# Own small load on ScalarE's queue, smaller first loads, head scores in row groups of 32, new order lists

## The chip, the cores and the metric

The kernel runs on the 8 cores of one Trainium2 chip. Every core takes 8 of the 64 sequences and nothing is exchanged between cores. The time is the device time of the slowest core, in microseconds (us). Before the change the median of 3 runs is 227.14 us (227.02 to 227.16).

## The reference

Six sublayers follow one another on x (64 sequences of 64 rows of 256), each followed by adding x and a layer norm. Every one but the first and the fifth stays as it is:

```python
x = LN(x + attn_alibi(x, Wq, bq, Wk, bk, Wv, bv, Wo, bo, slopes))   # 16 heads of 16, bias -slope*|i-j|
x = LN(x + attn_wide(x, ctx, wq, wk, wv, wo))                       # one head of 256
x = LN(x + ffn_int8(x, W1, B1, W2, B2))                             # 256 -> 1024 -> 256
x = LN(x + attn_fourier(x, W_q, W_kv, W_o))
x = LN(x + attn_cross_int8(x, ctx, mask, wq, bq, wk, bk, wv, bv, wo, bo))   # 16 heads of 16
x = LN(x + moe(x, Wr, Wg, Wu, Wd, Sg, Su, Sd, Wsg))                 # 8 experts, all computed, best 2 kept
# scores of one head: q (64 x 16) times k (64 x 16) transposed
```

## The kernel before

A core holds its 512 rows as four tiles of 128 rows (two sequences each). Each sublayer is a phase (ALIBI, WIDE, FFN, FOURIER, CROSS, then ROUTING and EXPERTS), and each phase is cut into parts: a part is one engine's short run of instructions for one tile, with its semaphore waits ahead of it. Two more groups of parts, "prepare" and "split", turn weights into the forms that later phases use: "split" loads the expert weights in 32 slices of 200 KB, ScalarE makes the float16 high half and a scaled copy (L642, L643), GpSimd the low half (L648), and four staging buffers limit how far the loads run ahead, since SyncE waits at L636 for `w_lo_done`.

The order of the parts on each engine is written out: `DUE` (L81) gives each part's instances a due time in us, and `schedule` sorts an engine's parts by it. Due times fix the order and nothing else. Every engine works through its list in order, so a part that waits holds up all behind it. The DMAs of the list go out on SyncE's queue.

The first two heads phases share `heads_attention` (L671), run once with `cross=False` (ALIBI) and once with `cross=True` (CROSS). For one tile:

- TensorE part "qk" (L779): in ALIBI the query and key projections, 8 float32 matmuls, which the profile records as 16 passes; in CROSS the keys alone.
- VectorE part "keys" (L945): adds the bias and writes copies of the keys with masks on. The contraction of one matmul runs over a row group of 64 partitions, that is 4 heads, so there are HQ = 4 copies, in each of which only one head's rows are left. ALIBI: both column halves on VectorE. CROSS: one half on VectorE, the other on ScalarE as 4 activations (L871).
- ScalarE part "keys" (L875): the queries with bias, two activations; it waits for the last masked key.
- TensorE part "scores" (L738): 8 matmuls of 64 rows by 64 columns with 256 columns moving (4 heads by 64 keys), and one `scored` at the end.
- VectorE "biased" (L911) and "largest" (L917), GpSimd "shift" (L1002), ScalarE "exp" (L896), each in two halves; then TensorE "probs" (L792), ScalarE "probs" (L883), TensorE "weighed" (L836).
- TensorE "values" (L820), ScalarE "values" (L891): they wait for the masked keys and the queries.

```python
for c in range(KC):
    for rg in range(2):
        for bt in range(2):
            rows = slice(64 * rg, 64 * rg + 64)
            m = e.matmul(S[64 * bt:64 * bt + 64, rg, c * D:(c + 1) * D],
                         s.qt[rows, p, c, 64 * bt:64 * bt + 64],
                         s.kt[rows, c, :, 64 * bt:64 * bt + 64], start=True, stop=True)
m.then_inc(s.scored, 1)
```

At the start SyncE sends, in this order: `a0_qk` (query and key weights, 512 KB), the first two tiles of x turned (128 KB each), `a0_small` (238 KB: biases, masks, slopes, distances, identity), `a0_vo`, x, then `four` (1920 KB), `late` (1487 KB), the third tile, the first expert slice, `c0`, `ffn`, the fourth tile and three slices. GpSimd fills v_pairs, minus_half, ones and euler (L475 to L478) and TensorE waits for all four (`filled`) before 8 matmuls on ones (L1806), which only keep it busy. VectorE begins (`first_vector`, L485 to L488) with a wait for `a0_small`: two copies of a mask, a scaled bias, and the product of slopes and distances (`alibi`, 128x1024), which "biased" adds to the scores. The first "keys" part stands behind it. TensorE's list begins qk.0, values.0, scores.0, qk.1, fourier.0 (L567, products of Fourier weights, which wait for `four`), values.1, scores.1, fourier.1, qk.2, probs.0 (the number is the tile, for probs the half tile).

Of the kernel before, what the change touches and what calls it, by code (L numbers as in the profile page):

```python
# [22 lines left out]
HQ = 4  # L23
F1 = 1024
# [30 lines left out]
WARMING = 8  # L55
# [16 lines left out]
def landed(u, n=1):  # L72
# [20 lines left out]
    "gpsimd": {
        (ALIBI, "apply"): (39.9, 47.2, 54.6, 62.8),
        (WIDE, "apply"): (58, 64.4, 71.3, 81),
        (FFN, "apply"): (76.7, 86, 92.7, 102.8),
        (FOURIER, "apply"): (94.2, 106.2, 111.7, 123.6),
        (CROSS, "apply"): (123.1, 134.4, 155.6, 176.2),
        (EXPERTS, "apply"): (202.2, 205.8, 206.3, 212.7),
        (ALIBI, "rows"): (18.2, 29.1, 29.8, 33.6),  # L100
        (ALIBI, "shift"): (14.7, 17.2, 26.2, 28.1, 31.6, 32.6, 42.6, 43.6),
        (ALIBI, "rstd"): (38.2, 46.2, 53.6, 61.8),
        (WIDE, "rstd"): (57, 63.3, 70.1, 79.9),
        (FFN, "rows"): (66.7, 67.4, 73.2, 90.9),
        (FFN, "round"): (68.7, 77.2, 81.6, 89.8),
        (FFN, "rstd"): (75.7, 84.9, 91.6, 101.5),
        (FOURIER, "cross"): (89.3, 99.3, 106.7, 114),
        (FOURIER, "rstd"): (93.2, 104.2, 110.6, 122.2),
        (CROSS, "rows"): (96.3, 130.4, 144.3, 152.2),
        (CROSS, "shift"): (105.2, 107.1, 117.6, 118.9, 128.3, 129.4, 143.3, 145.9),  # L110
        (CROSS, "sum"): (119.9, 131.3, 151.5, 173.1),
        (CROSS, "rstd"): (121.4, 133.4, 153.8, 175.1),
        (ROUTING, "exp"): (126.5, 139.7, 160, 180.1),
        (EXPERTS, "rstd"): (181.9, 201.4, 205, 211.7),
        ("split", "low"): (30.5, 35.6, 36.5, 39, 40.4, 44.6, 47.7, 48.7, 51, 55.1, 58.5, 59.4, 64.9, 65.8, 73.8,
            74.8, 78.3, 86.5, 87.4, 88.3, 97, 97.9, 103.3, 112.2, 113.1, 134.9, 135.8, 141.5, 142.4, 145, 152.8,
            156.1),
    },
    "scalar": {
        (ALIBI, "keys"): (10.4, 16.6, 27.8, 38),  # L120
        (ALIBI, "values"): (12.2, 20.6, 31.6, 41.9),
        (ALIBI, "exp"): (21.4, 24.5, 27.3, 29.3, 32.7, 34, 43.7, 46.4),
        (ALIBI, "probs"): (25.5, 25.9, 31.1, 33.2, 41.4, 42.7, 50.8, 51.5),
        (ALIBI, "turned"): (29.8, 43.2, 49.4, 58.3),
        (WIDE, "x_turned"): (41.1, 48.3, 56, 64.3),
        (WIDE, "queries"): (44.2, 51.3, 58.8, 67.8),
        (WIDE, "exp"): (46.9, 53.9, 62.1, 74.1),
        (WIDE, "values"): (48.6, 54.3, 62.8, 75.1),
        (WIDE, "probs"): (52, 57.2, 63.6, 75),
        (FFN, "x_turned"): (62.6, 68.1, 74.5, 83.7),  # L130
        (FFN, "gelu"): (66, 71.2, 77.3, 86.5),
        (FFN, "turned_0"): (70.6, 79.4, 84.1, 91.8),
        (FFN, "turned_1"): (72.2, 81.3, 85.6, 93.2),
        (FOURIER, "x_turned"): (78.2, 87.5, 93.7, 103.8),
        (FOURIER, "square"): (80.9, 90, 97.1, 106.8),
        (FOURIER, "turned"): (88.3, 98.3, 104.5, 112.5),
        (CROSS, "turned"): (96.8, 109.1, 117.2, 127.5, 148.6, 171),
        (CROSS, "keys"): (100.4, 112.8, 122.2, 134.3),
        (CROSS, "values"): (107.3, 117.8, 130, 158),
        (CROSS, "exp"): (106.2, 108.2, 118.6, 120, 129.4, 130.8, 148.1, 148.9),  # L140
        (CROSS, "probs"): (109.5, 110.4, 120.5, 121.7, 132.9, 133.4, 156.9, 158.8),
        (ROUTING, "x_high"): (124.2, 136.4, 157.4, 178.1),
        (EXPERTS, "silu"): (126.7, 132.7, 134, 136.2, 136.9, 138.7, 139.7, 140.6, 142.4, 142.9, 144.6, 146.5,
# [8 lines left out]
        ("prepare", "heads_scales"): (44.5,),
        ("split", "high"): (23.7, 34.6, 35.4, 36.8, 38.5, 39.4, 40.3, 45, 49.9, 52.2, 53, 55.1, 60.1, 60.9,
            66.9, 68.3, 69.2, 78.5, 79.9, 81.8, 92.3, 94, 94.8, 95.7, 102.3, 110.8, 124.4, 137.1, 138.9, 141.6,
            143.1, 153.7),
    },
    "vector": {
        (ALIBI, "keys"): (8.9, 15.1, 26, 36.6),
        (ALIBI, "biased"): (13.2, 14.5, 21.5, 23, 29.6, 30.2, 39.9, 40.5),
        (ALIBI, "largest"): (13.9, 16.4, 25.4, 27.3, 30.8, 31.4, 41.8, 42.4),  # L160
        (ALIBI, "inverse"): (28.6, 39.3, 47.8, 54.9),
        (ALIBI, "outputs"): (28.9, 41.1, 48.1, 55.2),
        (ALIBI, "projected"): (32, 45, 52.1, 60.2),
        (ALIBI, "stats"): (32.5, 45.5, 52.5, 60.8),
        (ALIBI, "moments"): (37.9, 45.9, 53.3, 61.6),
        (ALIBI, "minus_mean"): (39.5, 46.4, 53.5, 62.3),
        (WIDE, "keys"): (44.6, 51.7, 59.3, 68.9),
# [28 lines left out]
        (FOURIER, "sum"): (91.5, 101.4, 108.8, 119.8),
        (FOURIER, "stats"): (92, 101.9, 109.5, 120.2),
        (FOURIER, "moments"): (92.4, 103.5, 110.4, 121),
        (FOURIER, "minus_mean"): (93.4, 104.3, 110.8, 121.2),
        (CROSS, "x_max"): (94.8, 106.9, 112.5, 124.2),  # L200
        (CROSS, "x_scale"): (95.3, 107.4, 113.8, 125.5),
        (CROSS, "x_inverse"): (95.7, 108, 114.8, 125.7),
# [468 lines left out]
def heads_attention(k, ph, cross):  # L671
# [49 lines left out]
    def tensor(e, part, t):  # L721
# [39 lines left out]
        if part == "qk":  # L761
# [10 lines left out]
            elif t == 0:  # L772
                e.wait_ge(k.loaded["a0_qk"], 16)
# [1136 lines left out]
```

## Time and profile before

| | |
|---|---|
| median of 3 runs | 227.14 us (227.02 to 227.16) |
| profiled execution, own time | 227.8 us |
| span of the slowest core (core 4), first to last instruction | 225.8 us |
| spans of the eight cores | 224.0 to 225.8 us |
| busy: TensorE, VectorE, ScalarE, GpSimd | 200.2, 154.8, 135.8, 105.7 us |
| TensorE instructions | 1721 matmul passes |
| data loaded per core | 17.23 MB |

A row of the timeline gives start, duration, engine, source line, operation, output<-input and count; in brackets stands how long the engine had been idle before it, and what released it. A row of a window gives for each engine the busy time and count, then TensorE's granted clock as a share of full speed (1.00 is 2.4 GHz, 0.50 is 1.2 GHz), the share in which the DMA engines were busy, and GB/s. PE is TensorE's matmuls, PEld its weight loads, DVE VectorE, ACT ScalarE, POOL GpSimd, SPq SyncE's queue.

### The profile page before, as it was taken

The page shows a single profiled execution, that of the slowest core. Times are in us where ns is not written, and L with a number is a line of the kernel's source. Part 1 is how long each engine was busy: PE and PEld are TensorE (multiplying, and loading weights), DVE is VectorE, ACT ScalarE, POOL GpSimd, SP SyncE. Part 2 cuts the span into 40 slices and gives each one's busy share as a digit, 9 for nine tenths or more (in the row PEclk, how much of TensorE's full clock was granted, in tenths as well). Part 3 has the DMA queues.
Part 4 walks back from the last instruction along what each step waited for, and adds up shares of the span by engine and source line. Part 5 has one row for each costly group of instructions (what it writes and reads, how often), then busy time and mean ns, then how long its engine had stood idle before and what let it go on. Part 6 is the DMA issues. An engine that isn't in the chain of part 4 may idle for free. (4 is left out here: it accounts for less than half of the span.)

```text
span 225.8 us, 4911 instructions; the slowest of 8 cores (224.0 to 225.8 us)
## 1 busy us (share of the span) xinstructions
PE 200.2 (89%) x1721; PEld 153.4 (68%) x1723; DVE 154.8 (69%) x480; ACT 135.8 (60%) x311; POOL 105.7 (47%) x156
## 2 busy tenths in 40 slices
PE   6589999999998787888797887999999999999990
PEld 6467878888877554555475656667877876867780
DVE  0418979976567979979989789587546665474522
ACT  2022569998889898486784799776753323434310
POOL 2004076777568594875844756575532034000232
PEclk9959999999999999999999999999999999999997
DMA  6999982643572031232104000210000000000010
GB/s 149 310 307 324 337 308 91 126 106 72 132 163 76 6 74 36 67 75 72 37 0 102 7 0 0 54 31 31 1 0 3 3 0 0 3 0 0 23 51 25
DMA packets 9880, 18.07 MB, mean 80 GB/s; under 512 B 1664, under 2 KB 8960, under 8 KB 9344
## 3 DMA queue, kind: packets, MB, share of 16 engines
q1 hardware_dynamic: 9856, 17.76, 28.1%
q8 instruction: 14, 0.23, 0.4%
q14 instruction: 10, 0.08, 0.1%
HBM read 17.23 MB, written 0.52 MB: 79 GB/s over the span
## 5 line engine op out<-in xcount | busy, mean ns | idle before, releaser
L1596 PE MATMUL ps<-w_hi,shared 128*128 128x352 f16 x192 | 42.0, 313 | 0.6 <-DVE shared L1659 0.6
L1632 ACT ACTIVATE ex_silu<-ps 128x176 f32<-128x176 f32 x48 | 15.1, 318 | 29.3 <-PE ps L1596 28.4
L648 POOL TENSOR_TENSOR w_lo<-w_staged,w_hi 128x400 f16<-128x400 f32 x32 | 30.7, 975 | 2.2 <-ACT w_staged L643 2.2
L1002 POOL TENSOR_TENSOR h_scores<-h_scores,h_row_max 128x512 f32<-128x512 f32 x16 | 16.6, 1044 | 29.3 <-DVE h_row_max L917 29.2
L1659 DVE SCALAR_TENSOR_TENSOR shared<-ex_silu,ex_coefs,ps 128x176 f32<-128x176 f32 x48 | 18.7, 394 | 14.2 <-ACT ex_silu L1632 13.7
L1623 PE MATMUL ps<-w_hi,shared 128*128 128x256 f16 (+1 forms) x136 | 25.2, 273 | 0.0
L1596 PEld LDWEIGHTS ps<-w_hi,shared 128*128 128x128 f16 x192 | 17.7, 98 | 8.8 <-issue 1.8
L1596 PE MATMUL ps<-w_lo,shared 128*128 128x352 f16 x96 | 22.1, 312 | 0.0
L1623 PE MATMUL ps<-w_lo,shared 128*128 128x256 f16 (+1 forms) x68 | 18.5, 272 | 0.0
L1671 DVE TENSOR_TENSOR shared<-ps,shared 128x512 f16<-128x512 f32 (+1 forms) x20 | 12.1, 604 | 8.7 <-ACT shared L1647 8.6
L642 ACT ACTIVATE w_hi<-w_staged 128x400 f16<-128x400 f32 x32 | 17.2, 539 | 1.2 <-DMA w_staged<-in_experts 1.2
L338 POOL TENSOR_SCALAR ln_odd_rstd<-ln_odd_mv 128x1 f32<-128x1 f32 x12 | 2.6, 219 | 31.3 <-DVE ln_odd_mv L323 31.3
L643 ACT ACTIVATE w_staged<-w_staged 128x400 f32<-128x400 f32 x32 | 17.1, 534 | 0.0
L1647 ACT CAST shared<-ps 128x512 f16<-128x512 f32 (+1 forms) x20 | 10.4, 518 | 9.5 <-PE ps L1608 8.6
L1623 PEld LDWEIGHTS ps<-w_hi,shared 128*128 128x128 f16 (+1 forms) x136 | 13.3, 98 | 2.6 <-issue 0.8
L1540 POOL TENSOR_TENSOR ex_router<-euler,ex_router 128x9 f32<-128x9 f32 x4 | 7.4, 1844 | 12.4 <-DVE ex_router L1684 12.4
L1596 PEld LDWEIGHTS ps<-w_lo,shared 128*128 128x128 f16 x96 | 9.4, 98 | 5.0
L738 PE MATMUL ps<-h_k_masked,h_q_t 64*64 64x256 f32 x128 | 9.6, 421 | 3.0 <-ACT h_q_t L875 3.0
L883 ACT COPY h_probs_t<-ps 128x512 f32<-128x512 f32 x16 | 9.2, 589 | 3.9 <-PE ps L792 3.8
L875 ACT ACTIVATE h_q_t<-ps,a_bq_scaled 128x128 f32<-128x128 f32 x8 | 2.5, 361 | 14.5 <-DVE h_k_masked L945 14.5
L917 DVE TENSOR_REDUCE h_row_max<-h_scores 128x8 f32<-128x512 f32 x16 | 10.7, 679 | 0.1
L1608 PE MATMUL ps<-w_a_small,shared 128*128 128x128 f32 (+1 forms) x68 | 10.7, 273 | 0.0
(225 smaller groups left out, 515.1 us busy)
## 6 DMA issues: line engine op xcount, KB each, us to landing
w_staged<-in_experts SPq DMA_DIRECT2D x32, 200.0 KB, 2.7
shared<-in_ffn SPq DMA_DIRECT2D x1, 2048.0 KB, 26.4
shared<-in_four SPq DMA_DIRECT2D x1, 1920.0 KB, 14.6
w_late<-in_late SPq DMA_DIRECT2D x1, 1487.0 KB, 18.8
w_c<-in_c SPq DMA_DIRECT2D x1, 1024.0 KB, 20.7
early<-in_a_qk SPq DMA_DIRECT2D x1, 512.0 KB, 3.7
h_x_t<-in_x_t SPq DMA_DIRECT2D x4, 128.0 KB, 11.7
early<-in_a_vo SPq DMA_DIRECT2D x1, 512.0 KB, 7.9
```

The source lines that it names most:

```text
L642: nc.scalar.activation(k.w_hi[:, i * EC:(i + 1) * EC], staged, ACT.Copy, scale=W_SCALE).then_inc(s_scaled, 1)
L643: nc.scalar.activation(staged, staged, ACT.Copy, scale=W_SCALE).then_inc(s_scaled, 1)
L648: e.tensor_tensor(k.w_lo[:, cols], we[:, i % STAGED, :], k.w_hi[:, cols], ALU.subtract).then_inc(k.w_lo_done, 1)
L917: e.tensor_reduce(s.mx[:, u % 2, heads], halves(u, half), X, ALU.max).then_inc(s.maxed, 1)
L1002: e.tensor_tensor(halves(u, half), halves(u, half), largest, ALU.subtract).then_inc(s.shifted, 1)
L1596: m = e.matmul(GU[i % 2][:, 0:2 * FE], xt[:, u % 2, a, n, :], gu[c][:, n, unit, :], start=(a + c + n == 0), stop=(a == 1 and n == KC - 1))
L1608: m = e.transpose(HT[0:rows, (n - 4 * g) * P:(n - 4 * g + 1) * P], h[:, u % 2, n * P:n * P + rows], k.ident)
L1623: m = e.matmul(Y, ht[0:rows, a, n, :], dn[c][0:rows, n, :], start=(n + a + c == 0), stop=(a == 1 and n == NH - 1))
L1632: nc.scalar.activation(act[:, i % 2], GU[i % 2][:, 0:FE], ACT.Silu, scale=LOGIT).then_inc(s.silu, 1)
L1647: nc.scalar.copy(ht[0:rows, 0, n0:n0 + nn, :], HT[0:rows, 0:nn * P].rearrange("p (n i) -> p n i", n=nn)).then_inc(s.ht_out, 1)
L1659: e.scalar_tensor_tensor(out=h[:, u % 2, unit * FE:(unit + 1) * FE], in0=act[:, i % 2], scalar=co[:, u % 2, min(unit, E8):min(unit, E8) + ...
L1671: e.tensor_tensor(ht[0:rows, 1, n0:n0 + nn, :], HT[0:rows, 0:nn * P].rearrange("p (n i) -> p n i", n=nn), ht[0:rows, 0, n0:n0 + nn, :], AL ...
```

## The change

1. Loads. `a0_qk` becomes `a0_q` and `a0_k` (256 KB each). `a0_small` loses its biases, masks and slopes to `a0_tiny` (26 floats in a partition, 13 KB), which ScalarE's queue sends as its first instruction; its 16 are counted on `loaded[0]`, so all waits on tile 0's load are raised by 16. SyncE's order becomes q, x turned 0, k, vo, small, expert slices 0 and 1, x turned 1, four, slices 2 and 3, x turned 2, x, then slice 4 (which waits for the first low half), ffn, x turned 3, slices 5 and 6, c0, slice 7, and later `late` ahead of slice 12.
2. Start. GpSimd fills ones first. TensorE waits for that one alone, then runs 10 matmuls on ones, and 4 more behind qk.0. ScalarE waits for two fills. VectorE's opening work waits for the tiny load and the fills; the product `alibi` becomes a part behind the first keys, and "biased" of tile 0 waits for it.
3. Scores. Row groups of 32 partitions (2 heads): two masked copies of the keys, 16 matmuls of 32 rows by 64 columns with 128 columns moving. The eight of the even groups come first; TensorE waits for them (`half_scored`) before the eight of the odd groups, which write into the same banks. "keys" writes half as much on VectorE, and in CROSS 2 activations stand where there were 4.
4. The order lists are new on all engines. TensorE's begins qk.0, (4 on ones), values.0, scores.0, qk.1, scores.1, values.1, fourier.0, probs.0, qk.2, probs.1, fourier.1, weighed.0. ScalarE's has the first expert slice ahead of keys.1, fourier.0 behind exp.2; GpSimd's has slices' low halves between the first shifts.
5. Some semaphores are merged (`ranks_done` into `wr_done`, `s_top` into `s_fam`).

```diff
+HM = 2
-WARMING = 8
+WARMING, WARMING_AGAIN = 10, 4
...
     def first_gpsimd(e):
+        e.memset(k.ones[:], 1.0).then_inc(k.filled, 1)
+        e.memset(k.half[:], -0.5).then_inc(k.filled, 1)
+        e.memset(k.euler[:], float(np.e)).then_inc(k.filled, 1)
         e.memset(k.vb[:], 0.0).then_inc(k.filled, 1)
...
     def first_vector(e):
-        e.wait_ge(k.loaded["a0_small"], 16)
         e.wait_ge(k.filled, 4)
+        e.wait_ge(k.heads.loaded[0], 32)
...
     def vector(e, part, i):
+        if part == "alibi":
+            e.wait_ge(k.loaded["a0_small"], 16)
+            e.tensor_tensor(k.alibi, a0["slopes"].unsqueeze(2).broadcast_to([P, H, SEQ]),
+                            a0["dist"].unsqueeze(1).broadcast_to([P, H, SEQ]), ALU.mult).then_inc(k.alibi_done, 1)
...
-            for c in range(KC):
-                for rg in range(2):
-                    for bt in range(2):
-                        rows = slice(64 * rg, 64 * rg + 64)
-                        m = e.matmul(S[64 * bt:64 * bt + 64, rg, c * D:(c + 1) * D],
-                                     s.qt[rows, p, c, 64 * bt:64 * bt + 64],
-                                     s.kt[rows, c, :, 64 * bt:64 * bt + 64], start=True, stop=True)
-            m.then_inc(s.scored, 1)
+            for odd in range(2):
+                if odd:
+
+                    e.wait_ge(s.half_scored, base + u + 1)
+                for c in range(KC):
+                    for rg in range(2):
+                        for bt in range(2):
+                            rows, at = slice(64 * rg + 32 * odd, 64 * rg + 32 * odd + 32), c * D + odd * P
+                            m = e.matmul(S[64 * bt:64 * bt + 64, rg, at:at + P], s.qt[rows, p, c, 64 * bt:64 * bt + 64],
+                                         s.kt[rows, c, :, 64 * bt:64 * bt + 64], start=True, stop=True)
+                m.then_inc(s.scored if odd else s.half_scored, 1)
...
-                for hh in range(HQ):
+                for hh in range(HM):
                     m = nc.scalar.activation(s.kt[:, 1, hh], K[:, P:2 * P], ACT.Identity,
-                                             bias=k.bkm[:, hh:hh + 1], scale=k.mask4[:, hh:hh + 1])
+                                             bias=k.bkm[:, hh:hh + 1], scale=k.mask_pair[:, hh:hh + 1])
...
                 e.scalar_tensor_tensor(
-                    out=s.kt[:, c], in0=K[:, c * P:(c + 1) * P].unsqueeze(1).broadcast_to([P, HQ, P]),
-                    scalar=bk[:, c:c + 1], in1=k.mask4.unsqueeze(2).broadcast_to([P, HQ, P]), op0=ALU.add,
+                    out=s.kt[:, c], in0=K[:, c * P:(c + 1) * P].unsqueeze(1).broadcast_to([P, HM, P]),
+                    scalar=bk[:, c:c + 1], in1=k.mask_pair.unsqueeze(2).broadcast_to([P, HM, P]), op0=ALU.add,
...
         def _(e):
 
-            e.wait_ge(k.filled, 4)
+            e.dma_start(k.tiny[:], io["a0_tiny"]).then_inc(k.heads.loaded[0], 16)
+            e.wait_ge(k.filled, 2)
             nc.scalar.activation(k.scratch[:], k.half[:], ACT.Exp)
...
+            e.wait_ge(k.filled, 1)
+            warm(WARMING)
             for phase, part, t in schedule("tensor"):
                 phases[phase]["tensor"](e, part, t)
+                if (phase, part, t) == (ALIBI, "qk", 0):
+                    warm(WARMING_AGAIN)
```

## Rows read from the trace of the kernel before

**Rows 1.** The page: 40 slices of the span, TensorE's busy tenths and granted clock

```profile
PE   6589999999998787888797887999999999999990
PEclk9959999999999999999999999999999999999997
```

**Rows 2.** Windows of 20 us on core 4, columns as in the section on the profile

```profile
80.00:100.00 20.00, 16.37 (x92) 10.66 (x93) 17.41 (x60) 14.95 (x28) 15.16 (x24) 1.00 0.29 70
...
180.00:200.00 20.00, 20.00 (x160) 15.08 (x159) 11.45 (x42) 7.12 (x20) 4.65 (x7) 1.00 0.01 2
```

**Rows 3.** Timeline of core 4, its first 27 us

```profile
2.03 3.78 PE L1806 MATMUL ps<-ones 128*128 128x128 f32 x16 [2.03 <-POOL euler L478]
...
3.52 0.43 SPq L469 DMA_DIRECT2D shared<-in_four  x1
...
5.60 2.89 PE L779 MATMUL ps<-h_x_t,early 128*128 128x128 f32 x16
...
8.35 0.28 DVE L485 COPY v_pairs<-w_a_small 128x32 f32<-128x32 f32 x2 [8.35 <-DMA w_a_small<-in_a_small]
...
8.60 1.22 DVE L488 TENSOR_TENSOR early<-w_a_small 128x1024 f32<-128x1024 f32 x1
...
9.74 1.40 DVE L945 SCALAR_TENSOR_TENSOR h_k_masked<-ps,w_a_small 128x512 f32<-128x512 f32 x2
11.17 0.63 ACT L875 ACTIVATE h_q_t<-ps,a_bq_scaled 128x128 f32<-128x128 f32 x2 [8.93 <-DVE h_k_masked L945]
...
11.90 2.00 PE L820 MATMUL ps<-early,h_x_t 128*64 128x128 f32 x16 [3.41 <-ACT h_q_t L875]
...
13.83 1.99 PE L738 MATMUL ps<-h_k_masked,h_q_t 64*64 64x256 f32 x16
...
15.75 3.02 PE L779 MATMUL ps<-h_x_t,early 128*128 128x128 f32 x16
...
18.60 1.89 PE L567 MATMUL ps<-shared 128*128 128x256 f32 x8
...
21.02 1.12 PE L820 MATMUL ps<-early,h_x_t 128*64 128x128 f32 x16 [0.52 <-ACT h_q_t L875]
...
22.06 1.09 PE L738 MATMUL ps<-h_k_masked,h_q_t 64*64 64x256 f32 x16
...
23.09 1.99 PE L567 MATMUL ps<-shared 128*128 128x256 f32 x8
...
24.91 1.95 PE L779 MATMUL ps<-h_x_t,early 128*128 128x128 f32 x16
```

**Rows 4.** One window of 1 us on core 4

```profile
11.00:12.00 1.00, 0.10 (x2) 0.13 (x4) 0.14 (x1) 0.63 (x2) 0.00 (x0) 0.50 1.05 327
```

**Rows 5.** Span and mean granted clock of two cores

```profile
core 0: 224.3 us, clock 0.992
...
core 4: 225.8 us, clock 0.978
```

**Rows 6.** Timeline of core 0: the projections of tiles 0 and 2

```profile
5.96 2.05 PE L779 MATMUL ps<-h_x_t,early 128*128 128x128 f32 x16 [0.20 <-DMA h_x_t<-in_x_t]
...
23.76 1.95 PE L779 MATMUL ps<-h_x_t,early 128*128 128x128 f32 x16
```

**Rows 7.** DMA issues: size, us from issue to landing

```profile
shared<-in_four SPq DMA_DIRECT2D x1, 1920.0 KB, 14.6
```

**Rows 8.** Timeline of core 4 past 119 us

```profile
119.17 1.13 PE L836 MATMUL ps<-v_pairs,h_probs_t 128*64 128x34 f32 x32
...
119.59 1.51 ACT L871 ACTIVATE h_k_masked<-ps,bk_masked,w_a_small 128x128 f32<-128x128 f32 x4
...
126.61 0.48 DVE L966 SCALAR_TENSOR_TENSOR w_c<-ps,hc_x_scales,c_sq 128x256 f32<-128x256 f32 x1
```

**Rows 9.** Groups by line: busy us, mean ns of one

```profile
L792 PE MATMUL ps<-w_a_small,h_scores 128*128 128x128 f32 x64 | 9.1, 275 | 0.3 <-ACT h_scores L896 0.3
...
L738 PEld LDWEIGHTS ps<-h_k_masked,h_q_t 64*64 64x64 f32 x128 | 4.5, 142 | 5.9 <-issue 2.7 <-ACT h_q_t L875 2.3
```

**Rows 10.** Waits of TensorE from 60 to 140 us: us in total, times, longest

```profile
PE ps L738 <- ACT h_q_t L875: 2.8, 3, 1.4
```

More of the change, by code:

```diff
@@ L91 @@
-        ("prepare", "small"): (2,),
+        (ALIBI, "load"): (1.1, 3.9, 5.7, 18.2),
+        (WIDE, "load"): (32.9, 38.5, 42.5, 50.7),
+        (CROSS, "load"): (46.1, 47.4, 73.2, 99.1),
+        (EXPERTS, "store"): (190.7, 206.2, 213.7, 215.3),
+        ("prepare", "values_out"): (2,),
+        ("prepare", "rows"): (6.1,),
+        ("prepare", "four"): (4.3,),
+        ("prepare", "late"): (45.2,),
+        ("prepare", "c0"): (25.2,),
+        ("prepare", "ffn"): (17.7,),
+        ("split", "load"): (3, 3.4, 4.8, 5.2, 17.3, 21.7, 24.8, 32.4, 38.1, 42.1, 44.3, 44.8, 47, 50.3, 54.7,
+            61, 63.5, 66, 72.7, 74.1, 78.9, 87.3, 88.2, 89.1, 95.6, 98.7, 103.3, 113.5, 136.2, 137.1, 142.2,
+            143.1),
@@ L92 @@
+        ("prepare", "small"): (2.5,),
+        ("prepare", "keys"): (1.6,),
     },
     "gpsimd": {
[L94 to L117, printed above, removed]
+        (ALIBI, "apply"): (35.6, 48.1, 54.6, 62),
@@ new lines @@
+        (WIDE, "apply"): (59.5, 64.5, 71.2, 80.7),
+        (FFN, "apply"): (76.4, 85.8, 92.2, 98.6),
+        (FOURIER, "apply"): (94.1, 105.9, 111.4, 121.9),
+        (CROSS, "apply"): (122.4, 134, 153.6, 173.4),
+        (EXPERTS, "apply"): (190.1, 205.6, 213.2, 214.7),
+        (ALIBI, "rows"): (24.7, 38, 48.6, 50.2),
+        (ALIBI, "shift"): (15.3, 18.6, 19.8, 25.4, 34.6, 36.1, 40.1, 44.7),
+        (ALIBI, "rstd"): (33.7, 46.5, 51.3, 60.9),
+        (WIDE, "rstd"): (58.4, 63.4, 70, 79.7),
@@ new lines @@
+        (FFN, "rows"): (65.9, 67.1, 78.9, 83.1),
+        (FFN, "round"): (68.6, 76.9, 81.4, 89.7),
+        (FFN, "rstd"): (75.3, 84.7, 90.8, 96.9),
+        (FOURIER, "cross"): (89.1, 99.3, 105.5, 113.5),
+        (FOURIER, "rstd"): (93, 103.3, 110.3, 120.3),
+        (CROSS, "rows"): (96.2, 111.9, 134.5, 152),
+        (CROSS, "shift"): (104.5, 106.5, 117.2, 118.6, 128, 129, 144.3, 145.5),
+        (CROSS, "sum"): (119.6, 130, 148.4, 168.1),
+        (CROSS, "rstd"): (121.1, 133, 151.1, 172.4),
@@ L123 @@
[L123 to L141, printed above, removed]
@@ L152 @@
[L152 to L155, printed above, removed]
+        (ALIBI, "keys"): (8.6, 14.6, 24.4, 36.2),
+        (ALIBI, "values"): (10.6, 19, 31.3, 46.5),
+        (ALIBI, "exp"): (16.4, 22.2, 25.4, 32, 35.6, 39.9, 42.3, 46),
+        (ALIBI, "probs"): (21.7, 24.9, 33.4, 34.8, 40.5, 43.6, 48.7, 53.5),
@@ new lines @@
+        (ALIBI, "turned"): (29.4, 42.8, 48.2, 57),
+        (WIDE, "x_turned"): (39.7, 49.2, 55.8, 64.2),
+        (WIDE, "queries"): (43.3, 52.4, 58.5, 67.2),
+        (WIDE, "exp"): (48, 54.7, 62.1, 74),
+        (WIDE, "values"): (49.6, 55, 63.4, 74.9),
+        (WIDE, "probs"): (49.5, 58.7, 63.2, 74.7),
+        (FFN, "x_turned"): (63, 67.6, 74.2, 83.5),
+        (FFN, "gelu"): (65.9, 71.1, 77, 86.3),
+        (FFN, "turned_0"): (70.6, 79.1, 83.9, 91.7),
+        (FFN, "turned_1"): (72.1, 81.6, 85.4, 93.1),
@@ L159 @@
[L159 to L167, printed above, removed]
@@ L196 @@
[L196 to L202, printed above, removed]
-        (CROSS, "quantise"): (95.9, 108.3, 115.4, 126),
-        (CROSS, "projected"): (97.7, 110, 119, 129.4, 150.9, 172.5),
@@ L241 @@
-        ("prepare", "ffn_top"): (41.4,),
+        (ALIBI, "keys"): (7.7, 13.7, 23.5, 34.8),
+        (ALIBI, "biased"): (11.9, 12.5, 17.2, 18.4, 28.1, 31.5, 38.6, 39.9),
+        (ALIBI, "largest"): (14.5, 17.8, 19, 19.6, 28.8, 32.9, 39.3, 42.9),
+        (ALIBI, "inverse"): (26.7, 38, 46.9, 55.3),
+        (ALIBI, "outputs"): (27.8, 38.3, 47.1, 55.6),
+        (ALIBI, "projected"): (32.1, 44.8, 50.1, 59.5),
+        (ALIBI, "stats"): (32.5, 45.2, 50.6, 59.9),
+        (ALIBI, "moments"): (33.5, 46.2, 51, 60.7),
@@ new lines @@
+        (ALIBI, "projected"): (30.9, 43.7, 49, 58.4),
+        (WIDE, "x_turned"): (39.2, 48.7, 55.2, 62.9),
+        (WIDE, "qk"): (40.2, 49.9, 56.5, 65.2),
+        (WIDE, "scores"): (45.1, 53.5, 60.2, 70.5),
+        (WIDE, "values"): (46.8, 52.5, 61.7, 69.1),
+        (WIDE, "probs"): (48.9, 58.3, 62.8, 74.4),
+        (WIDE, "weighed"): (51.7, 59.3, 64.3, 75.8),
+        (WIDE, "projected"): (55.4, 60.8, 67.4, 77.4),
+        (FFN, "x_turned"): (62.6, 67.1, 73.7, 83.1),
+        (FFN, "hidden"): (63.4, 68.2, 74.7, 83.9),
@@ L545, in sync @@
             load(e, "a0_small")
-        if part == "vo_and_rows":
+        if part == "keys":
+            load(e, "a0_k")
+        if part == "values_out":
             load(e, "a0_vo")
+        if part == "rows":
             e.dma_start(k.x[:], io["x"]).then_inc(k.x_loaded, 16)
-        if part == "others":
-            load(e, ("four", "late", "c0", "ffn")[i])
+        if part in ("four", "late", "c0", "ffn"):
+            load(e, part)
     def tensor(e, part, i):
@@ L776, in tensor @@
                     continue
+                if t == 0 and not cross and dst is K:
+                    e.wait_ge(k.loaded["a0_k"], 16)
                 for c in range(KC):
```

358 lines of the change are left out of this document (188 added, 170 removed), and 9 rows, old and new, of the table DUE.

## The prediction

> **What bounds the kernel now.** I read the slices first. TensorE is full from about 20 us on, dips between 90 and 140 us, and is full again to the end; its clock is at full speed but for one slice near 14 us [rows 1]. The windows of 20 us say the same: 20.00 of 20 us busy late in the expert phase, 16.37 of 20 in the fourth phase, where VectorE has 17.41 [rows 2]. So the end is TensorE's work plus TensorE's empty or slow time, and that lies at the start and in the middle.
>
> The start is read in the timeline [rows 3]. Tile 0's projection begins at 5.60 right behind the matmuls on ones and runs 2.89 us; tile 2's takes 1.95, so part of it ran at half clock. Then TensorE stands empty for 3.41 us. VectorE has waited until 8.35 for the small load, spends 1.22 on the distance product at 8.60, and only then writes the masked keys (1.40); the queries follow (0.63), and TensorE resumes at 11.90. While it stood empty its clock fell: 0.50, that is 1.2 GHz, in the window at 11 us [rows 4]. Values, scores and tile 1's projection all run at that level, until about 18 us.
>
> Does a microsecond at the start reach the end? Two cores answer. Core 0 ran its first projection at full clock (2.05 us) and begins tile 2's at 23.76; core 4 begins it at 24.91 [rows 3, 6]. The lag is 1.15 us there and 1.5 in the spans, 224.3 and 225.8 [rows 5]. It goes through undiminished, and the slow cores are those with the coldest start.
>
> **The start, step by step** (core 4, whose execution this is).
> - Matmuls on ones: 8 took 3.57 us from start to the projection's start, so 0.45 each. Ten take 4.5; they start up to 1 us sooner, as they wait for one fill and not four. The projection begins near 5.5: nothing won. But TensorE has then been busy longer, and I take tile 0's projection at the full-speed 1.95 instead of 2.89: 0.9 won, ending near 7.5. Its two weight loads are needed at 5.5 and 6.5; each has less ahead of it than before.
> - VectorE: opening work rests on the 13 KB load, long landed. Keys start at once. Two writes of 128x256 take 0.9 together, from one of 0.48 [rows 8] and from the overlap that makes 1.40 of two full ones. With 0.63 for the queries and 0.1 of handovers, values.0 starts at 9.1, not 11.9: **2.8 us won** in all. Two masked copies give 0.5 of it, the moved product and its load most of the rest. The 4 further matmuls fill 0.9 to 1.8 us of the gap.
> - Clock: the gap left is under 1 us, so I expect no fall. From start to next start, values take 1.93 cold and 1.04 warm, scores 1.92 and 1.03, the projection 3.02 and 1.95 [rows 3]: **2.85 won**.
> - The moved product (1.22) runs while values.0 and scores.0 do; if its load landed past 10 us, "biased" would wait for it.
> - New order: scores.1 and values.1 now come ahead of the Fourier products. Tile 1's projection ends at 13.5, its keys and queries need 1.65, and TensorE stands empty for that, where before 1.89 us of Fourier work lay there. From 15.2: scores 1.43 (below), values 1.04, Fourier 1.89, done at 19.6. Before, the same set was done at 23.09. **Lead 3.5 us**, two dearer scores counted. The Fourier weights landed at 3.52 + 14.6 = 18.1 [rows 3, 7]; with 1.93 MB ahead of them instead of 2.03 they come no later, needed at 17.6, so at most 0.5 is lost.
>
> **The scores.** Before: 16 passes of 256 columns, 1.03 us to the next part. Now 32 of 128, the same columns on as many tiles of the array at once. The seam is new: the odd groups wait for the even ones to be out. A pass takes 275 ns where the burst issues one in 32, so about 0.24 until the last is out, then a weight load of 0.14 [rows 9]: **0.4 us more a step**. Lower bound 0: 32 small passes of L836 take 1.13, the old scores 1.09 [rows 3, 8]. Upper bound 1.2: 16 passes of 128 columns on two tiles take 1.12 (L820), and were each half as slow, the step would take 2.24. I take 0.4, since the 64x64 form runs on four tiles at once already. Two of eight steps are counted above. Two more stand in the full ALIBI stretch: 0.8 lost, lead 2.7.
>
> **CROSS.** Four steps cost 1.6. In return VectorE's key write is 0.27 shorter, ScalarE's four activations (1.51) become two: queries are ready 1.0 us sooner. TensorE waited for them 2.8 us in three times, 1.4 at most [rows 10]; at most 2.2 of that can go, and since other waits lie behind, I credit half, 1.1. Net 0.5 lost: **lead 2.2**.
>
> **At nothing:** expert slices converted between the first tiles' parts (ScalarE 1.1, GpSimd 1.0 each) lie beside TensorE's queue; were the cover gone, each would delay an "exp" or a "shift" by that much. On SyncE's queue, ffn, tile 3 and c0 now stand behind a slice that waits for GpSimd's first low half near 17 us; a slip of some us there is covered, since tile 3 is projected only at 32 and c0 used at 40 by the new list. `late` goes out at 45, used past 55. ScalarE's issue of the tiny load (0.4) falls in its idle start. The merged semaphores gate work long done. The other new orders: 0, between -1 and +1.
>
> **Sum.** 225.8 - 2.2 = 223.6 of span; the execution's own 227.8 becomes 225.6. The profiled execution stands 0.66 above the median of the runs, so for the median 227.14 - 2.2 = **224.9 us**.
>
> **Rivals.**
> 1. *The scores' weight loads bind (slower).* Twice the loads, each 64 columns wide as before. At L820's pace, 16 loads and passes in 1.04 us, a step takes 2.1, 1.1 to 1.2 more: 8 x 0.8 = 6.4 above my sum, 231.3. It turns the sign from 0.68 a step (2.2 / 8 above 0.4). Against it: L836 gets through 32 such pairs in 1.13 us, 35 ns each. By the Trainium skill, page "TensorE: Matmul & The Clock Gate", section "LDWEIGHTS (loading the stationary operand)", a load takes its columns over 1.2 GHz whatever its rows, 53 ns here: an estimated 1.7 us a step, 0.8 more with the seam, and 228.1 in all. The trace's 35 ns speaks against that rule as a spacing, so I hold it small.
> 2. *Same: the lead is used up.* The new lists make later waits (VectorE 17.4 of 20 us), or the clock falls all the same in the gap of 1.65 us ahead of scores.1: cold passes cost up to 2.85, and little is left. 226.8 to 227.4. Against it: the lag between cores 0 and 4 carried through, and 1.4 us of waiting did not lower the clock later.
> 3. *Loads bind at the start.* Tile 1 now stands behind two slices and 1.8 MB; if it lands past 11.5 or the key weights past 6.5, 0.5 to 1.5 us go: 225.4 to 226.4, still faster.
> 4. *More is won.* The whole 2.2 in CROSS is recovered and the seam costs 0.2: 1.1 and 1.6 more, 222.2 to 223.8.
>
> **Numbers.** A difference within 0.2% (0.45 us) can't be told from none. Forecast (224.0 to 225.5) 0.40; rival 4 0.16; rival 3 0.14; rival 2 0.14; rival 1 0.10; a slower outcome by a bad order elsewhere 0.04; rest 0.02 on the faster side. Faster 0.72, same 0.14, slower 0.14. Range 222.8 to 227.4: it leaves out rival 1, the bad order and the best of rival 4.
>
> **What would show it.** values.0 near 9.1 with clock 1.00 from 11 to 18 us; no wait of VectorE for the small load ahead of the keys; an L738 burst near 1.5 us in 32 passes; the Fourier products done by 20; shorter waits for L875 in CROSS; all cores' spans within 1 us. Wrong, if the bursts take over 1.7, the clock still falls, or the lead at 20 us is gone at 60.

## The result, and the profile after

The changed kernel takes 224.85 us (223.49 to 225.11, 4 runs) where the kernel before took 227.15 beside it: a ratio of 0.9877, 95% interval 0.985 to 0.9905. The medians of all executions differ by 2.3 us, and the ratio, which like every ratio here is taken over fast executions alone (no die set back as a whole, and within 1.5% of the kernel's fastest), says 2.8; the forecast was 2.2. The profiled execution took 225.11 us, with a span of 223.1 on its slowest core, core 1.

So the sum came out, and the place did not. This section shows where the time went, against the forecast's two numbers on the way, a lead of 3.5 us at 20 us and of 2.7 at the fourth phase.

The spans and granted clocks of the cores after; before it was 224.3 and 225.8 on cores 0 and 4 [rows 5]:

```profile
core 0: 219.9 us, clock 0.994
core 1: 223.1 us, clock 0.982
core 2: 222.0 us, clock 0.987
```

Core to core the kernel gained more than the slowest cores show: core 0 is 4.4 us shorter, slowest against slowest it is 2.7. The time of an execution goes with its worst core: the three at 224.8 to 225.1 us have a core with a mean clock of 0.981 or 0.982, the fourth, 223.49, has none under 0.986. The slices of the page, for core 1, say where to look, since one slice still has half the clock:

```profile
PE   8869999999999877878998798999999999999990
...
PEclk9995899999999999999999999999999999999998
```

The timeline of core 1, which answers to [rows 3]; the source lines stand 12 to 25 further down than before:

```profile
0.98 4.63 PE L1831 MATMUL ps<-ones 128*128 128x128 f32 x20 [0.98 <-POOL euler L486]
5.41 2.57 PE L802 MATMUL ps<-h_x_t,early 128*128 128x128 f32 x16
...
8.02 0.88 DVE L970 SCALAR_TENSOR_TENSOR h_k_masked<-ps,w_a_tiny 128x256 f32<-128x256 f32 x2 [2.78 <-PE ps L802]
...
9.46 1.23 DVE L500 TENSOR_TENSOR early<-w_a_tiny,w_a_small 128x1024 f32<-128x1024 f32 x1 [0.57 <-DMA w_a_small<-in_a_small]
...
9.65 1.11 PE L843 MATMUL ps<-early,h_x_t 128*64 128x128 f32 x16 [0.78 <-ACT h_q_t L898]
...
10.70 1.42 PE L760 MATMUL ps<-h_k_masked,h_q_t 32*64 32x128 f32 x32
...
12.50 2.05 PE L802 MATMUL ps<-h_x_t,early 128*128 128x128 f32 x16 [0.38 <-DMA h_x_t<-in_x_t]
...
16.18 1.88 PE L760 MATMUL ps<-h_k_masked,h_q_t 32*64 32x128 f32 x32 [1.63 <-ACT h_q_t L898]
...
17.99 2.03 PE L843 MATMUL ps<-early,h_x_t 128*64 128x128 f32 x16
...
19.95 3.78 PE L581 MATMUL ps<-shared 128*128 128x256 f32 x8
...
24.09 1.95 PE L802 MATMUL ps<-h_x_t,early 128*128 128x128 f32 x16
```

And of core 0, then of core 4:

```profile
7.36 1.16 PE L802 MATMUL ps<-h_x_t,early 128*128 128x128 f32 x8 [0.68 <-DMA early<-in_a_k]
...
16.26 1.42 PE L760 MATMUL ps<-h_k_masked,h_q_t 32*64 32x128 f32 x32 [1.63 <-ACT h_q_t L898]
17.61 1.14 PE L843 MATMUL ps<-early,h_x_t 128*64 128x128 f32 x16
18.68 1.99 PE L581 MATMUL ps<-shared 128*128 128x256 f32 x8
...
20.95 1.95 PE L802 MATMUL ps<-h_x_t,early 128*128 128x128 f32 x16
```

```profile
15.62 1.61 PE L760 MATMUL ps<-h_k_masked,h_q_t 32*64 32x128 f32 x32 [1.63 <-ACT h_q_t L898]
...
21.87 1.95 PE L802 MATMUL ps<-h_x_t,early 128*128 128x128 f32 x16
```

By 16.2 us cores 0 and 1 are level, and it goes the way of the forecast, if a microsecond later: the keys are written at 8.02 and not at 9.74, values start at 9.65 (core 1) and 10.19 (core 0) and not at 11.90, the clock stays up. Then both wait 1.63 us for the queries of tile 1, the new gap that the prediction counted. The clock is still at 1.00 in that wait; on core 1 it falls behind it, 0.8 us after TensorE has resumed. The Fourier products then take 3.78 us where core 0 needs 1.99, and tile 2's projection starts at 24.09 against 20.95. Those 3.14 us are the 3.2 between the two spans, undiminished. The windows show the clock itself, 0.50 (1.2 GHz) against 1.00 (2.4 GHz), on core 1, then on core 0, then on core 4:

```profile
14.50:16.25 1.75, 0.12 (x5) 0.07 (x7) 1.47 (x3) 0.63 (x2) 0.10 (x1) 1.00 0.91 304
16.00:18.00 2.00, 1.73 (x33) 1.16 (x33) 0.06 (x1) 0.91 (x3) 1.85 (x2) 0.73 0.86 273
18.00:20.00 2.00, 2.00 (x21) 1.67 (x17) 1.87 (x4) 0.70 (x2) 0.59 (x2) 0.50 0.92 329
20.00:23.00 3.00, 3.00 (x8) 2.46 (x8) 1.20 (x3) 0.73 (x2) 2.48 (x3) 0.50 1.15 264
```

```profile
16.00:18.00 2.00, 1.65 (x40) 1.24 (x41) 0.39 (x2) 0.90 (x3) 1.77 (x2) 1.00 0.85 265
18.00:20.00 2.00, 2.00 (x20) 1.70 (x17) 2.00 (x4) 1.52 (x4) 1.07 (x2) 1.00 0.90 322
```

```profile
21.00:23.00 2.00, 2.00 (x18) 1.90 (x17) 0.00 (x0) 0.93 (x2) 0.77 (x1) 1.00 1.15 370
```

It fell there on five of the eight cores (1, 2, 3, 4, 7), always 0.8 to 1.9 us after the end of the wait. On two others (5, 6) it fell between 118 and 128 us, where the waits just ahead were 0.7 us at most, and on core 0 nowhere. The five did not pay the same. Core 1 stays at 0.50 until 23.8 us, the other four only until 20.1 to 21.9. From the start of scores.1 to tile 2's projection core 0 needs 4.7 us, cores 2, 3, 4 and 7 need 6.3, core 1 needs 7.9: 1.6 us lost on four cores, and 3.2 on the one that sets the time.

So the slowest core is level at the start: values and scores of tile 1 and the first Fourier products are done at 23.5 on core 1, and were at 23.1 on core 4. Core 4 had its own fall before, at 0.50 from 11.0 to 17.8 us. The first fourth-phase matmul (FOURIER coefs, tile 0) starts at 83.5 on core 1 and started at 84.3 on core 4: 0.8 won, where the forecast had 2.7. From there to TensorE's last matmul it took 135.9 us before, on core 0 and on core 4, and 134.3 after, on core 0 and on core 1 (135.8 and 136.0 on cores 5 and 6, whose clock falls in it): 1.6 won, where the forecast lost 0.5. The two misses, 1.9 and 2.1 us, have opposite signs.

Waits of TensorE from 60 to 140 us, core 1:

```profile
PE ps L1340 <- ACT diag L1348: 3.1, 4, 1.1
PE ps L792 <- DVE w_c L991: 1.3, 2, 1.1
...
PE ps L760 <- ACT h_q_t L898: 0.9, 2, 0.7
```

The wait for the queries fell from 2.8 in three times to 0.9 in two [rows 10]. The groups of the page, answering to [rows 9], show 256 passes and as many loads for the scores; the mean of one pass, 289 ns, holds those at half clock:

```profile
L760 PE MATMUL ps<-h_k_masked,h_q_t 32*64 32x128 f32 x256 | 11.1, 289 | 3.2 <-ACT h_q_t L898 2.5
...
L760 PEld LDWEIGHTS ps<-h_k_masked,h_q_t 32*64 32x64 f32 x256 | 7.1, 136 | 6.6 <-PE ps L760 2.6
```

### The profile page after: what moved, and what is told of

It reads as the page before. It is cut to its first block, busy times and chain, and to the rows that moved or that the text cites. A ratio compares the mean times of both kernels' runs of the same rounds, so it can differ in the third digit from the quotient of the medians.

```text
span 223.1 us, 5190 instructions; the slowest of 8 cores (219.9 to 223.1 us)
## 1 busy us (share of the span) xinstructions
PE 202.9 (91%) x1863; PEld 157.8 (71%) x1863; DVE 151.8 (68%) x480; ACT 132.7 (59%) x303; POOL 104.9 (47%) x156
## 4 chain that ended last, share of the span: by engine, by line
PE 40%; issue 4%; ACT 3%; POOL 2%; DVE 2%; POOLq 0%; ACTq 0%
PE ps L1621 19%; PE ps L1648 8%; PE ps L1633 3%; PE ps L760 2%; PE ps L859 1%; PE ps L843 1%; PE ps L815 1%; PE ps L802 1%; PE ps L1594 1%; POOL ln_odd_rstd L347 1%; PE ps L792 0%; ACT h_q_t L898 0%; POOL w_lo L662 0%; DVE w_c L991 0%; ACT w_staged L657 0%
## 5 line engine op out<-in xcount | busy, mean ns | idle before, releaser
L662 POOL TENSOR_TENSOR w_lo<-w_staged,w_hi 128x400 f16<-128x400 f32 x32 | 29.9, 944 | 14.8 <-ACT w_staged L657 14.8
L1027 POOL TENSOR_TENSOR h_scores<-h_scores,h_row_max 128x512 f32<-128x512 f32 x16 | 17.1, 1072 | 22.9 <-DVE h_row_max L942 22.6
L1565 POOL TENSOR_TENSOR ex_router<-euler,ex_router 128x9 f32<-128x9 f32 x4 | 7.3, 1818 | 16.2 <-DVE ex_router L1709 16.2
L760 PE MATMUL ps<-h_k_masked,h_q_t 32*64 32x128 f32 x256 | 11.1, 289 | 3.2 <-ACT h_q_t L898 2.5
L760 PEld LDWEIGHTS ps<-h_k_masked,h_q_t 32*64 32x64 f32 x256 | 7.1, 136 | 6.6 <-PE ps L760 2.6
L919 ACT ACTIVATE h_scores<-h_scores 128x512 f32<-128x512 f32 x16 | 10.0, 631 | 1.8 <-POOL h_scores L1027 1.6
```

The source lines that it names most:

```text
L662: e.tensor_tensor(k.w_lo[:, cols], we[:, i % STAGED, :], k.w_hi[:, cols], ALU.subtract).then_inc(k.w_lo_done, 1)
L760: m = e.matmul(S[64 * bt:64 * bt + 64, rg, at:at + P], s.qt[rows, p, c, 64 * bt:64 * bt + 64], s.kt[rows, c, :, 64 * bt:64 * bt + 64], sta ...
L1027: e.tensor_tensor(halves(u, half), halves(u, half), largest, ALU.subtract).then_inc(s.shifted, 1)
```

## Experiments

Eleven kernels ran, in three groups, each group on one chip. Each ratio is to the kernel before beside it (227.98, 227.46 and 227.25 us). The changed kernel ran again in the second group: 224.41 us, 0.9864 (0.9824 to 0.9905), a second measurement that agrees. There cores 0, 1, 2 and 7 were the ones whose clock fell, so the cores are not marked by their place.

> The changed kernel once more, on the chip of the next three, to compare them with. 0.985 to 0.99 of the kernel before. The clock falls on about half of the cores ahead of scores.1, and the slowest core is one on which it fell.

**The gap filled.** Seven more matmuls on ones stand in the 1.63 us gap:

```diff
                 if (phase, part, t) == (ALIBI, "qk", 0):
                     warm(WARMING_AGAIN)
+                if (phase, part, t) == (ALIBI, "qk", 1):
+                    warm(7)
```

> Seven more matmuls on ones behind tile 1's projection, in the 1.63 us in which TensorE stands empty ahead of scores.1. Theory: in that gap the clock falls on most cores and costs them 1 to 3 us; filled, the clock stays at 1.00 to 20 us on all cores, tile 2's projection starts at 21 to 21.7 everywhere instead of 20.95 to 24.09, and the time falls to 222.0 to 223.3 us. Rival: the fall depends on the whole sparse start (the waits for the key weights, for tile 1's load), which stays: the clock still falls on some cores and the time stays within 0.5 us of 224.85. Second rival: the filling delays scores.1 and nothing is won.

No core lost its clock behind that gap any more, which shows that the gap had brought the falls there. The ratio is 0.9866 (0.9834 to 0.9897), that of the change. The six cores on which the clock stayed up had spans of 219.4 to 221.1. Core 0, with 222.2, lost it earlier, behind a wait of 1.88 us for the key weights. The slowest, core 2 with 224.7, lost it later, behind a wait of 1.27 us at 38 us that follows a burst of small matmuls. Core 0, then core 2:

```profile
8.02 2.00 PE L802 MATMUL ps<-h_x_t,early 128*128 128x128 f32 x8 [1.88 <-DMA early<-in_a_k]
```

```profile
36.02 1.13 PE L859 MATMUL ps<-v_pairs,h_probs_t 128*64 128x34 f32 x32
38.42 1.88 PE L760 MATMUL ps<-h_k_masked,h_q_t 32*64 32x128 f32 x32 [1.27 <-ACT h_q_t L898]
```

The metric is the slowest of eight, and with one weak place gone another core fell at the next.

**More places filled.** Four matmuls on ones between the halves of tile 0's projection, five and three ahead of two later scores, besides the seven:

```diff
+            for _ in range({(ALIBI, 3): 5, (CROSS, 1): 3}.get((ph, u), 0)):
+                e.matmul(S[:, 0, 0:P], k.ones[:], k.ones[:], start=True, stop=True)
             e.wait_ge(s.q_out, base + u + 1)
             e.wait_ge(s.k_out, base + u + 1)
```

> Beside the seven matmuls on ones behind tile 1's projection, four ahead of the key half of tile 0's, five ahead of ALIBI's scores.3 and three ahead of CROSS's scores.1, where single cores were seen to fall next. Theory (the clock falls wherever TensorE's work is thin for a while, on whichever core is caught, and the slowest core sets the time): no core falls, all spans lie within 1 us, and the time is 1 to 2 us below that of the changed kernel on the same chip. Rival: the slowest core is set by its loads (key weights up to 2.6 us late), the time stays within 0.5 us.

0.9902 (0.987 to 0.9933), against 0.9864 for the change in the same group. No clock fell ahead of 128 us any more, where it did on cores 4 and 5. But the six cores whose clock did not fall end their matmuls at 215.8 to 216.8, where such a core ends at 214.6 after the change. The filling costs what it saves: on core 2 the five matmuls ahead of scores.3 put it off by 1.3 us, at a place where core 0 after the change does not wait at all.

**The four matmuls on ones behind tile 0's projection taken out.**

```diff
-WARMING, WARMING_AGAIN = 10, 4
+WARMING, WARMING_AGAIN = 10, 0
```

> The changed kernel without the four matmuls on ones behind tile 0's projection. Theory: the gap ahead of values.0 is then 1.85 us long, and the clock falls there on some cores, so that values, scores and tile 1's projection run at 1.2 GHz: 0.5 to 2 us longer than the changed kernel on the same chip. Rival: a gap under 2 us right behind a full projection does nothing: within 0.5 us.

0.997 (0.9937 to 1.0003), with a median of all ten executions of 228.51 us; the profiled one was the fastest, 225.49. Some cores are untouched there (core 5 ends at 214.3). Cores 0, 2 and 7 lose the clock early, behind the wait of 1.67 for the queries, which on core 0 follows one of 1.06 for the key weights:

```profile
7.72 1.16 PE L802 MATMUL ps<-h_x_t,early 128*128 128x128 f32 x8 [1.06 <-DMA early<-in_a_k]
10.56 1.12 PE L843 MATMUL ps<-early,h_x_t 128*64 128x128 f32 x16 [1.67 <-ACT h_q_t L898]
11.60 1.66 PE L760 MATMUL ps<-h_k_masked,h_q_t 32*64 32x128 f32 x32
13.19 3.40 PE L802 MATMUL ps<-h_x_t,early 128*128 128x128 f32 x16
```

Against the changed kernel of the same group (0.9864, 224.41 us) that is 2.4 us by the ratios and 4.1 by the medians: most of what the change wins hangs on these four matmuls.

**The kernel before with its gap filled.** Is a clock that stays up worth 2.85 us by itself? Behind the old kernel's first projection, 14 matmuls on ones:

```diff
                 phases[phase]["tensor"](e, part, t)
+                if (phase, part, t) == (ALIBI, "qk", 0):
+                    for _ in range(14):
+                        e.matmul(k.ps[:, 7, 0:P], k.ones[:], k.ones[:], start=True, stop=True)
```

> The kernel before with 14 more matmuls on ones behind tile 0's projection, so that TensorE isn't empty while it waits for the queries. My prediction's step on the clock says that what ran at 1.2 GHz cost 2.85 us: then the Fourier products of tile 0 would start at 16 and the time falls by 1 to 2.8 (0.988 to 0.996). The other theory: in the kernel before those products wait for the load of 1.9 MB, landed at 18.1, so only 0.5 us of the start at 18.6 can be won, tile 1's values begin at 20.1 to 20.5 instead of 21.0 and the time falls by 0.3 to 0.9 (0.996 to 0.999).

230.21 us, 1.0122 (1.0096 to 1.0148): slower, outside both expectations. Core 3 and core 7:

```profile
11.47 1.12 PE L820 MATMUL ps<-early,h_x_t 128*64 128x128 f32 x16 [0.38 <-issue]
12.51 1.09 PE L738 MATMUL ps<-h_k_masked,h_q_t 64*64 64x256 f32 x16
13.54 2.05 PE L779 MATMUL ps<-h_x_t,early 128*128 128x128 f32 x16
17.43 1.99 PE L567 MATMUL ps<-shared 128*128 128x256 f32 x8 [1.84 <-DMA shared<-in_four]
```

```profile
13.53 2.05 PE L779 MATMUL ps<-h_x_t,early 128*128 128x128 f32 x16
18.28 3.78 PE L567 MATMUL ps<-shared 128*128 128x256 f32 x8 [2.69 <-DMA shared<-in_four]
```

All that TensorE does sooner it gives back waiting for `four`. The three cores whose clock held throughout (0, 2 and 3) end their matmuls at 219.0, 219.6 and 218.4, where the six faster cores of before, each with a fall, end at 218.7 to 219.7: next to nothing is won. Five of the eight cores came out of that longer wait at half clock or lost it soon after, and they are the slowest.

**The distance product ahead of the keys again.**

```diff
-        ("prepare", "alibi"): (9.7,),
+        ("prepare", "alibi"): (0.5,),
```

> The changed kernel with the distance product, and its wait for the 226 KB load, ahead of the first keys again. Theory: the load lands at 9.4 us, so the keys start at 10.7 instead of 8.0, values.0 at 12.3 instead of 9.6, 2.7 later, the clock falls in the gap as before, and the time is 1.5 to 3 us longer: 226.3 to 227.8. Rival: tile 1's load and the Fourier weights bind there anyway, under 0.7 longer: 224.8 to 225.5.

231.11 us, 1.0135 (1.0113 to 1.0156), some 6 us above the change. `a0_small` now stands fifth on SyncE's queue, and on core 1 it landed at 10.38; TensorE stood 4.84 us and was at half clock from 12 until 29 us:

```profile
10.38 1.22 DVE L500 TENSOR_TENSOR early<-w_a_tiny,w_a_small 128x1024 f32<-128x1024 f32 x1 [4.61 <-DMA w_a_small<-in_a_small]
...
13.15 2.00 PE L843 MATMUL ps<-early,h_x_t 128*64 128x128 f32 x16 [4.84 <-ACT h_q_t L898]
...
17.36 3.78 PE L802 MATMUL ps<-h_x_t,early 128*128 128x128 f32 x16
```

So with the loads in their new order the product has to stand behind the first keys. The product moved with the old order of the loads was not tried.

**The old order with the new opening and the new scores.** All order lists are those of before; only the new parts get places.

```diff
-        (ALIBI, "scores"): (10.4, 15.3, 26.6, 36.9),
+        (ALIBI, "scores"): (12, 20.3, 28.5, 38.7),
```

> The changed kernel with the order lists of before on all engines (the product behind the first keys, the key weights behind tile 0's load, as these parts are new). Theory: the 3.5 us at the start come from the opening and the clock, which stay; fourier.0 fills the gap ahead of scores.1 again, so the clock does not fall; but the CROSS lead of 1.6 to 2.1 us belongs to the order at least in half. 223.5 to 225.5. Rival: the order brings nothing, 222.5 to 223.3, since the gap is gone. Other rival: the order brings it all, 226 or more.

232.69 us, 1.0179 (1.0143 to 1.0214). The Fourier products stand behind tile 1's projection again. They waited 3.1 to 5.3 us for `four` on every core, and the clock fell there on seven of eight. Core 2:

```profile
13.03 2.05 PE L802 MATMUL ps<-h_x_t,early 128*128 128x128 f32 x16
20.36 3.66 PE L581 MATMUL ps<-shared 128*128 128x256 f32 x8 [5.28 <-DMA shared<-in_four]
```

**The same with the old scores as well** (HM = 4 and the 8 matmuls of row groups of 64).

```diff
-HM = 2
+HM = 4
```

> The new opening and loads' sizes with the old lists and the old scores. Against the run with the old lists and the new scores (1.018 of before's) it tells what the new scores cost in the old order, a second time: the run of the new scores alone says 2.0 us more, so this one should come at 1.009 to 1.010. If the scores are cheap in any order (seam 0.3 a step, more given back in CROSS), it stays at 1.018 to 1.02. Fourier products of tile 0 wait for the load of 1.9 MB in either case.

229.54 us, 1.0100 (1.0068 to 1.0132). So the faster opening, alone, makes the kernel 2.3 us slower, and the new scores cost another 1.8 in the old order. Past the first FOURIER matmul this kernel takes 135.9 us on all eight cores, as before: what it loses, it loses ahead of that.

**The new scores alone, in the kernel before.** Part 3 of the change and nothing else.

```diff
-                for hh in range(HQ):
+                for hh in range(HM):
```

> The kernel before with part 3 alone: 32 partitions in a row group, two masked copies, the wait between the halves; orders, loads and opening of before. By my prediction's sum: 8 seams of 0.33 cost 2.6, the shorter keys give back 0.5 at the start and 1.1 in CROSS: 0.5 to 1.5 us slower than before. Rival: the shorter keys win more than the seams cost without any new order: 0.5 to 2 us faster than before. Second rival (the seam is all that counts): 2.5 us slower.

229.66 us, 1.0089 (1.0063 to 1.0116), 2.0 us slower. TensorE's waits for the queries fall from 2.8 to 0.9, and on core 3 waits of 1.1 in two times for the exponentials of the scores appear. On core 0 the first FOURIER matmul starts at 85.0 (83.1 before), and from there to the end it takes 135.7 (135.9): the loss lies ahead of 83 us, and past it the seams and the shorter key writes nearly cancel. Ahead of it the seams are not all: on core 0 the clock is at 0.50 until 19.0 us here, and was until 15.8 in the kernel before.

**The old scores in the new order.** The change with HM = 4 and the old matmuls, as above.

> The changed kernel with the scores as before: row groups of 64, four masked copies, no seam. Theory of the prediction: each of 8 steps is 0.3 us shorter (1.03 instead of 1.35 from start to next start) and the keys longer: 0.5 in ALIBI, 1.0 in CROSS. TensorE's wait ahead of the CROSS scores grows back to 1.2 to 1.4 for tiles 0 and 1. Sum: 0.3 x 8 = 2.5 won, up to 3.5 lost: 224.3 to 226.5. Rival: the CROSS lead of 1.6 to 2.1 us came from the shorter keys alone: 226.5 to 227.5. Other rival: it came from the new order: 223 to 224.

226.01 us, 0.9921 (0.9896 to 0.9946), where the change itself has 0.9877 and 0.9864: here the new scores win about 1.1 us. The same edit has two signs, by the order that it stands in. And with the old scores and the same opening the new order is some 4 us faster than the old one (0.9921 against 1.0100). In this profile the clock fell on cores 4 and 5 right behind a wait of 1.4 us ahead of a CROSS scores burst.

**The old order only late.** The due times of CROSS, routing and experts, and of the slices' halves past 90 us, from before; up to the fourth phase all as after.

```diff
-        (CROSS, "scores"): (101.5, 113.8, 123.5, 136.3),
+        (CROSS, "scores"): (102.5, 114.9, 124.3, 136.7),
```

> The kernel after, with the old due times for all parts of CROSS, routing and experts on all engines but SyncE, and for the slices' halves past 90 us; up to there the order is the new one. The stretch from fourier coefficients of tile 0 to TensorE's end took 135.9 us before and 134.3 after on undisturbed cores. If the new order there brings most of the 1.6 us, the stretch takes 135.5 to 136 here and the time is 1 to 1.7 above after's (0.993 to 0.997 of before's). If it is the shorter key writes and the scores (or what comes from the first 83 us), it stays at 134.3 to 134.8 and the time within 0.5 of after's (0.987 to 0.990).

230.35 us, 1.0116 (1.006 to 1.0173); the profiled execution, at 227.34, was the fastest of six. On core 0 after, the first FOURIER matmul, the last CROSS scores and the last matmul:

```profile
80.33 1.02 PE L1415 MATMUL ps<-f_in,early 128*128 128x512 f32 x2
...
138.87 1.42 PE L760 MATMUL ps<-h_k_masked,h_q_t 32*64 32x128 f32 x32
...
214.33 0.27 PE L1648 MATMUL ps<-w_hi,shared 64*128 64x256 f16 x1
```

and with the old order late, on core 7, whose clock holds there as well, where the same lines stand 24 nearer the top:

```profile
80.75 1.45 PE L1391 MATMUL ps<-f_in,early 128*128 128x512 f32 x3
...
143.38 1.42 PE L736 MATMUL ps<-h_k_masked,h_q_t 32*64 32x128 f32 x32
...
218.59 0.27 PE L1624 MATMUL ps<-w_hi,shared 64*128 64x256 f16 x1
```

From the first to the last of them 138.1 us instead of 134.3, all of it lost before the last CROSS scores (62.6 instead of 58.5). That is more than the expected 1.2 to 1.7. But the lists are a mixture here, old in one phase and new in the one before, and the mixture is worse than either: with the new scores and the old lists throughout (the two runs with the new scores in the old order) the stretch takes 135.7. So the 3.8 are no measure of the old order, which at these scores costs 1.4.

## Why the prediction was right in the sum and wrong on the way

- **The first projection at full speed from 5.5, its key weights in time:** in part. It started at 5.41, and on core 0 ran in halves of 1.27 and 1.16. On the slowest core, core 1, it took 2.57 and not 1.95, since its first six passes came 0.21 us apart and the others 0.11; cores 3 and 4 were slow in the same way. On the other five cores the key weights were late, by 0.68 to 1.51 us: rival 3, held at 0.14, took its part there.
- **Values at 9.1 instead of 11.9:** 9.65 on core 1 and 10.19 on core 0, so 1.7 to 2.25 won and not 2.8; the difference is the slow passes on core 1, and on core 0 mostly the wait for the key weights. The pieces were right: keys 0.88 (0.9 forecast), queries 0.63.
- **"The gap left is under 1 us, so I expect no fall ... 2.85 won":** this step failed. In the first gap the clock held on all eight cores (without the four matmuls on ones it fell behind it on three). That gap was not the trouble. Behind the next, the 1.65 us (measured 1.63) that the prediction itself had found and kept for rival 2, it fell on five cores of eight, though a whole projection of 16 full passes stood right ahead of it. The reason against rival 2, that a wait of 1.4 us had not lowered the clock later, was one case and no bound: in the run with the old scores it fell on two cores behind just such a wait.
- **A lead of 3.5 us at 20 us:** on core 0 the Fourier products start at 18.68 and are through at 20.5, 19.6 forecast; on the slowest core at 23.5, a lead of nothing. The extra lateness on core 0 is mostly the key weights. The wait for `four` was 0.67 at most, where the prediction had 0.5.
- **The clock and the opening as gains of their own:** not so. In the old kernel the load of `four`, landed at 18.1 [rows 3, 7], stands right behind; the prediction had that row and used it only for the new order. The two runs that sped up the start in the old order were 2.3 and 2.8 us slower. What the change wins at the start it wins because other work fills the time until `four` lands, which on the new list is scores.1 and values.1; these two were not moved by themselves.
- **The scores' seam, 0.4 a step:** from start to next start 1.35 against 1.03, so 0.32. Right, a little less. Rival 1 is refuted: a step's 32 loads and passes fit in 1.35 us, seam included, that is 42 ns for each. By the Trainium skill, page "TensorE: Matmul & The Clock Gate", section "LDWEIGHTS (loading the stationary operand)", a load takes its columns over 1.2 GHz, an estimated 53 ns here; the trace does not agree with that as a spacing for loads of 32 rows by 64 columns, and the measurement decides.
- **CROSS, 0.5 lost:** mis-sized. In the old order the new scores won 0.2 (135.9 to 135.7, cores whose clock holds), as more of the waits came back than the half that was credited. In the new order they won 1.0 (135.3 to 134.3).
- **"The other new orders: 0, between -1 and +1":** the other term that was mis-sized. Past the first FOURIER matmul the new order is worth 0.6 us with the old scores (135.9 to 135.3) and 1.4 with the new ones (135.7 to 134.3), while the early half of the order carries the start, as above. Of the 1.6 us won in all there, 1.0 comes ahead of the first CROSS scores (24.3 to 23.3 us), with the new scores in either order and never without them; 1.2 comes between the first and the last CROSS scores, and 0.6 is lost behind them. Which of the moved parts does it is open: the lists were moved as blocks, and no single part was tried.

The failed steps at the start (1.9 us too much won) and past 83 us (2.1 too little: 0.7 by CROSS, 1.4 by the order) cancel. That the forecast of 224.9 was met is luck. Of the rivals, 3 took its part at the start, 2 took place on the slowest cores there, and a gain of about the size of 4 in the middle.

## What to carry to other kernels

Before adding up what a stage wins, ask which load or wait stands right behind it: here 2 to 3 us won ahead of a late transfer were worth less than nothing until other work was moved in between. Where the metric is the slowest of eight cores, every gap in which the clock can fall counts with its chance on eight cores, so a step that leaves a gap is priced by the core that falls behind it. An edit's price belongs to the order it stands in: the new scores cost 1.8 to 2.0 us in the old lists and won 1.1 in lists made for them.

## What the runs showed of the hardware

The granted clock falls core by core. With the same program, the same wait of 1.63 us and the same projection ahead of it, it stayed at 1.00 through the wait, fell to 0.50 on five cores 0.8 to 1.9 us after TensorE had resumed, and stayed at 1.00 on three. A fall behind that wait cost 1.6 us on four cores and 3.2 on core 1, where it lasted twice as long. Falls also came behind waits of 1.27 and 1.4 us that follow bursts of small passes, and at 118 to 128 us with no wait over 0.7 us just ahead, while in the kernel before with its gap filled a wait of 2.29 us for `four` left the clock up on core 0. What decides between the cores, and how long a fall lasts, was not found.
